# Silu attention: queries and keys turned by transposing DMAs instead of TensorE and VectorE

## The chip, the cores and the metric

The program runs on one core of a Trainium2 chip. The metric is the device time of one execution, in microseconds (us); the number given for a kernel is the median of its runs. Names of engines: PE is TensorE, DVE is VectorE, ACT is ScalarE, POOL is GpSimd, and SP is SyncE, which here only issues DMAs.

## The reference, cut to what matters

The whole program is a stack of layers over 64 images of 1024 tokens (S) with 32 channels (C): two position-wise layers, an attention without softmax, an expert-choice layer, a softmax attention and a router layer. The change touches the third one alone, called Silu attention below:

```
q, k, v = silu(x @ Wq + bq), silu(x @ Wk + bk), silu(x @ Wv + bv)      # x is the layer-normed input
u = x @ Wu + bu
pos_attn = rel @ v                                                      # one Toeplitz matrix for all
scores = (q_h @ k_h.T) / sqrt(8);  scores = where(causal, scores * scores, 0)
self_attn = silu(scores) @ v_h                                          # 4 heads of 8 channels
a = layernorm(concat(self_attn, pos_attn)) * gamma + beta
out = relu((u * a) @ Wf + bf) + x
```

Queries and keys are kept as sums of bfloat16 parts (high, middle, low), so that a bf16 product with a contraction over 64 rows (8 slots of 8 channels) stands for the float32 product. Scores contract over those rows, so the parts have to lie with the channel on the partition, while the projection leaves them with the token on the partition: they must be turned.

## The kernel before, in words

The layer is a pipeline over images. A pass through the loop body is called a stage; in one stage five images are in work at different depths (`STAGES`): `prep` is the image being loaded, normalised, projected and split into parts, `next` is one image older, `own` is the image whose scores are computed, `prev` and `past` are finished and stored. Every engine walks the same 24 steps, n = 0 to 23, one for each unit of scores (a block of 128 keys against up to 512 queries for two heads), and each engine's program is written out by hand in that order: an instruction that waits holds up everything behind it on its engine. Twelve stages are unrolled in a hardware loop.

What the change and the prediction's steps touch:

- DVE, `split` (lines 1117 to 1143), at n = 16, 17, 22 and 23 of the image in `prep`: ten instructions that write `parts`, a bf16 tile of 128 tokens x (2 sides, 8 blocks of tokens, 4 heads, 8 slots, 8 channels). The tenth, line 1142, is the last DVE work of a stage.
- PE, `turn_parts` (lines 909 to 918), at n = 2, 3, 4 and 5 of the next stage (the image is then `next`): for each of k0, k1, q0 and q1 (keys and queries, each in two halves of two heads) eight 128x128 bf16 transposes against an identity matrix into a PSUM bank.
- DVE, `copy_parts` (lines 1060 to 1062), at n = 3, 4, 5 and 6: copies each bank to `kT` or `qT` in SBUF, two places each.
- PE, `scores` (lines 876 to 891), a stage later, reads `kT` and `qT`; unit n needs unit n - 2 read out of PSUM by DVE or ACT.
- DVE, `centre_x` (lines 1047 to 1050), at n = 4: waits for the load of `x_in` for the image in `prep`, then sums (line 1042) and centres (line 1044). POOL squares (line 750), DVE sums the squares (line 1054), POOL selects two score units (line 745) and makes the normalised image `xl` (lines 755, 757, 759). PE turns `xl` at n = 9 (line 931).
- SP, `body` (lines 714 to 721): for each stage first the load of `x_in` for the image in `prep` (line 719, 128 KB, two places), then the store of the result of `past` (line 712), which waits for DVE's `finish` (line 1099) at n = 1. So the load that belongs to one stage is issued behind the store of the stage before.

The PSUM uses other than scores share two banks in the order of `M_USES`; `M_PLACE` says at which n each comes. The four uses k0, k1, q0 and q1 are part of that list.

Of the kernel before, what the change touches and what calls it, by code (L numbers as in the profile page):

```python
# [7 lines left out]
BF16 = mybir.dt.bfloat16  # L8
# [396 lines left out]
def wait(eng, semaphore, value):  # L405

    if not isinstance(value, int) or value > 0:
# [4 lines left out]
B_UNROLL = 12  # L412
assert (B - 2 - B_LOOPED) % B_UNROLL == 0 and B_UNROLL % 4 == 0
U = 2 * C
M_USES = (("out", "past"), ("k0", "next"), ("k1", "next"), ("q0", "next"), ("q1", "next"), ("o0", "prev"), ("xlT", "prep"),
          ("o1", "prev"), ("qkv0", "prep"), ("qkv1", "prep"), ("pos", "next"), ("nT", "prev"), ("uT", "prev"))
M_PLACE = {0: ("out",), 2: ("k0",), 3: ("k1",), 4: ("q0",), 5: ("q1",), 7: ("o0",), 9: ("xlT",), 10: ("o1",), 11: ("qkv0",),
           13: ("qkv1",), 15: ("pos0",), 16: ("pos1",), 17: ("pos2",), 18: ("pos3",), 20: ("nT",), 21: ("uT",)}
M_OTHERS = ("qkv0", "qkv1", "out")

# [184 lines left out]
def silu_attention_layer(nc, t, kept):  # L605
# [3 lines left out]
    with ExitStack() as ctx:  # L609
        def sb(name, shape, dt=F32):  # L610
            return ctx.enter_context(nc.sbuf_tensor("b_" + name, shape, dt))
# [22 lines left out]
        qkv = sb("qkv", [P, 2, 3, J, C])  # L634
        left = sb("left", [P, 2, J, C])
        parts = sb("parts", [P, 2, J, H, SLOTS, D], BF16)
        qT = sb("qT", [P, 2, 2, S], BF16)
        kT = sb("kT", [P, 2, 2, S], BF16)
        v_pad = sb("v_pad", [P, 3, J, H, 32])
        sq = sb("sq", [P, SQ_RING, 2, HALF])  # L640
        wt = sb("wt", [P, RING, 2, HALF])
# [25 lines left out]
        def span(n):  # L667
# [13 lines left out]
        ln_step, ln_square, ln_var, xl_made, base_made = (  # L681
            sem("ln_step"), sem("ln_square"), sem("ln_var"), sem("xl_made"), sem("base_made"))
        qkv_made, split_step, v_made = sem("qkv_made"), sem("split_step"), sem("v_made")
        m_made, m_read = sem("m_made"), sem("m_read")
        scored, dve_read, act_squared = sem("scored"), sem("dve_read"), sem("act_squared")
        pool_squared, selected, weighed, summed = (
# [19 lines left out]
        @block.sync  # L706
        def _(sp):
            sp.dma_start(x_in[:, 0, :, :], image(src, 0)).then_inc(x_loaded[0], 16)

            def store(i):  # L710
                sp.wait_ge(result_made, i + 1)
                sp.dma_start(image(dst, i), result[:, :, :]).then_inc(stored, 16)

            def body(st):
                if "prep" in st.on:
                    q = st.image("prep")
                    if st.ref > B_FIRST:
                        wait(sp, base_made, q - 1)
                        sp.dma_start(x_in[:, st.place("prep", 2), :, :], image(src, q)).then_inc(x_loaded[st.place("prep", 2)], 16)
                if "past" in st.on:  # L720
                    store(st.image("past"))

            over_stages(sp, body)
            sp.wait_ge(stored, 16 * B)
# [127 lines left out]
        def _(pe):  # L852
# [5 lines left out]
            def body(st):  # L858
# [17 lines left out]
                def scores(n):  # L876
                    qc, kb, g = UNITS[n]
                    q0, m = span(n)
                    if n >= 2:
                        semaphore, value = scores_read(o, n - 2)  # L880
                        pe.wait_ge(semaphore, value)
                    else:
                        semaphore, value = scores_read(o - 1, N + n - 2)
                        wait(pe, semaphore, value)
                    if n == 0:
                        pe.wait_ge(m_read, st.shifted(len(M_USES) - len(M_OTHERS), M_READ[st.ref - 1, "q1"]))
                    u = st.place("own", 2)
                    for r in range(2):
                        rows = slice(64 * r, 64 * r + 64)
                        pe.matmul(p_s[n % 2][:, r, 0:m], kT[rows, u, g, kb * P:(kb + 1) * P], qT[rows, u, g, q0:q0 + m],  # L890
                                  start=True, stop=True).then_inc(scored, 1)

                def add_up(i, place, a):
# [11 lines left out]
                                        start=(a == FIRST_OF[qc]), stop=(a == LAST_OF[qc]), tile_position=(0, 32 * h),  # L905
                                        skip_group_check=True)
                    ins.then_inc(summed, 1)

                def turn_parts(name):
                    side, g = int(name[0] == "k"), int(name[1])  # L910
                    if name == "k0":
                        arrived(split_step, 10 * nx + 10)
                    at = seat(name)[:, :].bitcast(BF16)
                    for j in range(J):
                        ins = pe.transpose(at[:, j * P:(j + 1) * P],
                                           parts[:, side, j, 2 * g:2 * g + 2, :, :].rearrange("p h s d -> p (h s d)"),
                                           ident16[:, :])
                    ins.then_inc(m_made, 1)

                def turn_o(qc):  # L920
                    arrived(o_copied, 2 * p + 1 + qc)
# [67 lines left out]
                for n in range(N):  # L989
                    if "own" in st.on:  # L990
                        scores(n)
                    for name in M_PLACE.get(n, ()):
                        if name in ("k0", "k1", "q0", "q1") and "next" in st.on:
                            turn_parts(name)
                        elif name in ("o0", "o1") and "prev" in st.on:
                            turn_o(int(name[1]))
                        elif name == "xlT" and "prep" in st.on:
                            turn_xl()
                        elif name in ("qkv0", "qkv1") and "prep" in st.on:
                            project_qkv(int(name[-1]))  # L1000
                        elif name[:3] == "pos" and "next" in st.on:
                            positions(int(name[-1]))
                        elif name == "nT" and "prev" in st.on:
                            turn_normed()
                        elif name == "uT" and "prev" in st.on:
                            project_u()
                        elif name == "out" and "past" in st.on:
                            project_out()
                    if n % 2:
                        a = (n - LAG - 4) // 2  # L1010
                        if a >= 0 and "own" in st.on:
                            add_up(o, st.place("own", 3), a)
                        if a < 0 and "prev" in st.on:
                            add_up(p, st.place("prev", 3), NG + a)
# [4 lines left out]
        def _(dve):  # L1019
# [5 lines left out]
            def body(st):  # L1025
# [31 lines left out]
                    dve.tensor_copy(xlT[:, st.place("prep", 4), :, :].rearrange("p a t -> p (a t)"),  # L1057
                                    bank("xlT")[:, 0:2 * P]).then_inc(m_read, 1)

                def copy_parts(name):  # L1060
                    to = kT if name[0] == "k" else qT
                    dve.tensor_copy(to[:, st.place("next", 2), int(name[1]), :], bank(name)[:, :].bitcast(BF16)).then_inc(m_read, 1)

                def copy_pos():
                    dve.tensor_copy(cat[:, st.place("next", 3), :, C:U],
                                    bank("pos")[:, 0:J * C].rearrange("p (j c) -> p j c", c=C)).then_inc(m_read, 1)
# [50 lines left out]
                def split(k):  # L1117
                    if k == 0:
                        dve.wait_ge(qkv_made, 2 * q + 2)
                        ins = dve.tensor_copy(part(0), qk)  # L1120
                    elif k == 1:
                        dve.wait_ge(split_step, 10 * q + 1)
                        ins = dve.tensor_tensor(rest, qk, part(0), ALU.subtract)
                    elif k == 2:
                        dve.wait_ge(split_step, 10 * q + 2)
                        ins = dve.tensor_copy(part(3), rest)
                    elif k == 3:
                        dve.wait_ge(split_step, 10 * q + 3)
                        ins = dve.tensor_tensor(rest, rest, part(3), ALU.subtract)
                    elif k == 4:  # L1130
                        dve.wait_ge(split_step, 10 * q + 4)
                        ins = dve.tensor_copy(part(5, Q), rest[:, 0:J * H, :])
                    elif k == 5:
                        ins = dve.tensor_copy(part(4, K), rest[:, J * H:2 * J * H, :])
                    elif k == 6:
                        ins = dve.tensor_copy(pair(0, 1), again(0, 0))
                    elif k == 7:
                        ins = dve.tensor_copy(pair(1, 2), again(1, 0))
                    elif k == 8:
                        ins = dve.tensor_copy(part(2, Q), part(3, Q))  # L1140
                    else:
                        ins = dve.tensor_copy(part(1, K), part(3, K))
                    ins.then_inc(split_step, 1)

                for n in range(N):
                    if "own" in st.on and n in ON_DVE:
                        read_scores(n)
                    if "past" in st.on and n == 1:
                        finish()
                    if "next" in st.on:  # L1150
                        if n == 3:
                            copy_parts("k0")
                        if n == 4:
                            copy_parts("k1")
                        if n == 5:
                            copy_parts("q0")
                        if n == 6:
                            copy_parts("q1")
                        if n == 19:
                            copy_pos()  # L1160
                    if "prev" in st.on:
                        if n == 3:
                            copy_o(0)
# [1405 lines left out]
```

## Time and profile before

| | us |
|---|---|
| median of 3 runs (lowest, highest) | 6068.95 (6066.87, 6073.85) |
| profiled execution: span from first to last instruction, the only time the profile gives for it | 6064.5 |
| Silu attention, first to last store of a result at even pace (60 stores, 441.9 to 2347.2) | 1905.3 |
| a stage where nothing disturbs it | 31.31 |

The profiled execution has no separate time of its own beside the span; the span is 4.45 us below the median, for what lies before the first and behind the last instruction. On the page, a slice row gives the busy share of an engine in 40 equal slices of the span (9 is 90% or more); Silu attention fills slices 3 to 16. Expert choice follows it, and the softmax attention fills the rest. In a timeline the columns are: start in us from the span's start, duration of the merged pieces, engine, line, operation, output and input, count, and in brackets the idle time ahead and what ended it.

### The profile page before, as it was taken

How to read it: one execution, taken by the hardware profiler on the slowest of the kernel's cores; microseconds unless marked ns; L12 is line 12 of the kernel's file. 1: busy time of each engine (PE TensorE's matmuls, PEld its weight loads, DVE VectorE, ACT ScalarE, POOL GpSimd, SP SyncE). 2: the span in 40 equal slices, each digit the busy share in tenths (PEclk: the TensorE clock that was granted, in tenths of full speed). 3: DMA queues.
4: the chain of work that ended last, by engine and by line, in shares of the span. 5: the costliest groups of instructions: out<-in, count | busy, mean ns of one | idle time of the engine just before them, and what ended most of it. 6: DMA issues, size and time to landing. Idle time of an engine off the chain costs nothing.

```text
span 6064.5 us, 145558 instructions
## 1 busy us (share of the span) xinstructions
PE 5411.5 (89%) x43064; PEld 2287.0 (38%) x43064; DVE 4920.5 (81%) x9311; ACT 4808.2 (79%) x8146; POOL 3146.1 (52%) x3711
## 2 busy tenths in 40 slices
PE   6679999999999999468999999999999999999997
PEld 5234444444444444352333333333333333333332
DVE  7857667667677676658999999999999999999995
ACT  1159989999899899315888888888888888888887
POOL 1147777777777777632444444444444444444443
PEclk9889999999999999777999999999999999999999
DMA  3010000000000000230000000000000000000000
GB/s 114 22 48 10 9 11 10 9 10 10 9 10 10 9 10 8 63 115 7 9 9 9 9 10 9 9 9 10 10 9 9 10 9 9 9 10 9 9 8 5
DMA packets 400111, 104.64 MB, mean 17 GB/s; under 512 B 348547, under 2 KB 398676, under 8 KB 398804
## 3 DMA queue, kind: packets, MB, share of 16 engines
q1 hardware_dynamic: 398163, 94.72, 7.2%
q8 instruction: 409, 6.70, 0.5%
q14 instruction: 387, 3.16, 0.2%
q10 hardware_dynamic: 1152, 0.05, 0.0%
HBM read 61.17 MB, written 33.56 MB: 16 GB/s over the span
## 4 chain that ended last, share of the span: by engine, by line
PE 25%; DVE 17%; issue 7%; POOL 3%; ACT 2%; DVEq 1%; ACTq 0%; POOLq 0%
DVE d_peaks L2355 13%; PE d_p_o L2193 8%; PE d_p_s L2180 5%; PE d_p_k L2205 4%; PE d_p_s L2293 2%; POOL d_rstd L1989 2%; PE d_p_s L2168 2%; ACT d_wt L2077 2%; PE d_p_s L2251 1%; PE d_p_s L2233 1%; PE d_p_s L2242 1%; DVE d_squares L2373 1%; DVE d_total L2365 1%; POOL d_xl L1993 1%; ACT d_answers L2073 1%
## 5 line engine op out<-in xcount | busy, mean ns | idle before, releaser
L2355 DVE TENSOR_REDUCE d_peaks<-d_p_k 128x1 f32<-128x512 f32 x4096 | 2576.9, 681 | 203.4 <-PE d_p_k L2205 167.9
L2077 ACT ACTIVATE d_wt<-d_p_s 128x512 f32<-128x512 f32 x4096 | 2214.7, 616 | 333.2 <-PE d_p_s L2180 326.7
L2205 PE MATMUL d_p_k<-d_kT,d_qT 64*128 64x512 bf16 x4096 | 1320.6, 387 | 122.4 <-DVE d_peaks L2355 118.9
L2180 PE MATMUL d_p_s<-d_qT,d_kT 64*128 64x512 bf16 x4096 | 1339.7, 384 | 11.3 <-issue 10.8
L830 ACT ACTIVATE b_wt<-b_sq 128x1024 f32<-128x1024 f32 (+3 forms) x1536 | 1240.5, 845 | 10.1 <-issue 10.1
L2193 PE MATMUL d_p_o<-d_wt,d_v_pad 128*32 128x512 f32 x8192 | 1095.3, 607 | 4.5 <-ACT d_o_sb L2082 3.8
L739 POOL TENSOR_TENSOR b_sq<-b_sq 128x1024 f32<-128x1024 f32 (+1 forms) x512 | 849.5, 1680 | 233.6 <-DVE b_sq L1037 233.6
L819 ACT ACTIVATE b_sq<-b_p_s 128x1024 f32<-128x1024 f32 (+2 forms) x1024 | 776.5, 758 | 183.8 <-PE b_p_s L890 177.7
L1037 DVE TENSOR_TENSOR b_sq<-b_p_s,bc_tri 128x1024 f32<-128x1024 f32 (+1 forms) x512 | 551.5, 1088 | 272.8 <-PE b_p_s L890 207.0
L2180 PEld LDWEIGHTS d_p_s<-d_qT,d_kT 64*128 64x128 bf16 x4096 | 330.6, 93 | 1067.7 <-ACT d_wt L2077 782.8
L2032 POOL TENSOR_TENSOR d_answers<-d_answers,d_mix 128x2048 f32<-128x2048 f32 x64 | 233.0, 3641 | 938.5 <-DVE d_mix L2456 938.5
L903 PE MATMUL b_p_o<-b_wt,b_v_pad 128*32 128x512 f32 (+2 forms) x6144 | 672.4, 510 | 1.5 <-ACT b_wt L830 1.0
L890 PE MATMUL b_p_s<-b_qT,b_kT 64*128 64x512 bf16 (+3 forms) x3072 | 503.2, 338 | 144.4 <-DVE b_sq L1037 120.1
L2205 PEld LDWEIGHTS d_p_k<-d_kT,d_qT 64*128 64x128 bf16 x4096 | 322.5, 93 | 427.6 <-DVE d_peaks L2355 360.4
L1982 POOL TENSOR_TENSOR d_square<-d_centred 128x256 f32<-128x256 f32 x128 | 78.3, 612 | 682.0 <-DVE d_centred L2368 682.0
L890 PEld LDWEIGHTS b_p_s<-b_qT,b_kT 64*128 64x128 bf16 x3072 | 137.7, 93 | 749.6 <-issue 262.2
L745 POOL TENSOR_SCALAR_AFFINE_SELECT b_sq<-b_sq 128x256 f32<-128x256 f32 x512 | 285.6, 561 | 207.4 <-ACT b_sq L819 186.0
L956 PE MATMUL b_p_m<-b_qkv,bc_rel 128*128 128x224 f32 (+7 forms) x1920 | 326.1, 312 | 0.0
L956 PEld LDWEIGHTS b_p_m<-b_qkv,bc_rel 128*128 128x128 f32 x1920 | 276.6, 190 | 37.6 <-issue 25.8
L2034 POOL TENSOR_TENSOR d_answers<-d_answers 128x1024 f32<-128x1024 f32 (+2 forms) x192 | 279.2, 1454 | 15.1
L2073 ACT ACTIVATE d_qT<-d_p_s 128x1024 bf16<-128x1024 bf16 x256 | 267.4, 1045 | 19.4 <-PE d_p_s L2261 15.7
L2193 PEld LDWEIGHTS d_p_o<-d_wt,d_v_pad 128*32 128x32 f32 x8192 | 161.4, 108 | 289.1 <-issue 268.6
(293 smaller groups left out, 7536.8 us busy)
## 6 DMA issues: line engine op xcount, KB each, us to landing
c_slots<-t SPq DMA_DIRECT2D x128, 128.0 KB, 2.5
a_xt<-in_x SPq DMA_DIRECT2D x4, 2048.0 KB, 15.1
a_w<-in_L_conv_W SPq DMA_DIRECT2D x64, 128.0 KB, 2.7
t<-a_rows SPq DMA_DIRECT2D x32, 256.0 KB, 2.4
b_x_in<-t SPq DMA_DIRECT2D x64, 128.0 KB, 2.7
t<-b_result SPq DMA_DIRECT2D x64, 128.0 KB, 2.2
t<-c_slots SPq DMA_DIRECT2D x64, 128.0 KB, 1.9
d_x_in<-t SPq DMA_DIRECT2D x64, 128.0 KB, 2.8
```

The source lines that it names most:

```text
L739: pool.tensor_tensor(at, at, at, ALU.mult).then_inc(pool_squared, 1)
L819: act.activation(sq[:, n % SQ_RING, :, 0:m], p_s[n % 2][:, :, 0:m], ACT.Square).then_inc(act_squared, 1)
L830: act.activation(wt[:, n % RING, :, 0:m], sq[:, n % SQ_RING, :, 0:m], ACT.Silu, scale=1.0 / D).then_inc(weighed, 1)
L890: pe.matmul(p_s[n % 2][:, r, 0:m], kT[rows, u, g, kb * P:(kb + 1) * P], qT[rows, u, g, q0:q0 + m], start=True, stop=True).then_inc(scored, 1)
L903: ins = pe.matmul(p_o[qc][32 * h:32 * h + 32, q0 - qc * HALF:q0 - qc * HALF + m], v_pad[:, place, kb, h, :], wt[:, (2 * a + h // 2) % RING ...
L956: ins = pe.matmul(at[:, n0 * C:(n0 + count) * C], rel[:, x0:x0 + P], v[:, m0:m0 + count, :].rearrange("p j c -> p (j c)"), start=(d == 0), ...
L1037: dve.tensor_tensor(sq[:, n % SQ_RING, :, 0:m], p_s[n % 2][:, :, 0:m], tri[:, 0:m].rearrange("p (r m) -> p r m", r=1).broadcast_to([P, 2, m]),
L2077: act.activation(wt[:, n % RING, :], tile(n)[:, :], ACT.Exp, scale=SCALE).then_inc(s_used, 1)
L2180: pe.matmul(seat(n)[:, :], kT[rows, win.slot("own"), h // 2, kb * P:(kb + 1) * P], qT[rows, win.slot("own"), h // 2, qc * HALF:(qc + 1) * ...
L2193: ins = pe.matmul(p_o[32 * h:32 * h + 32, :], v_pad[:, slot, kb, h, :], wt[:, (H * a + h) % RING, :], start=(kb == 0), stop=(kb == J - 1), ...
L2205: pe.matmul(free_bank((m, r))[:, :], qT[rows, slot, g, j * P:(j + 1) * P], kT[rows, slot, g, half * HALF:(half + 1) * HALF], start=True, s ...
L2355: dve.tensor_reduce(peaks[:, m, r:r + 1], bank((m, r))[:, :], X, ALU.max).then_inc(k_used, 1)
```

## The change

Transposes and copies by PE and DVE go. SP issues two transposing DMAs for each image, one for keys and one for queries, each from `parts` (128 partitions x 2048 bf16, 512 KB) to a place of `kT` or `qT`. They are issued behind the load and the store of their stage, and wait for the tenth instruction of `split`. `kT` and `qT` have three places and another order of their axes. PE's first scores of a stage wait for the DMAs of that image, and the first instruction of `split` waits for the DMAs of the image before. The four uses leave the list of the two PSUM banks.

```diff
-M_USES = (("out", "past"), ("k0", "next"), ("k1", "next"), ("q0", "next"), ("q1", "next"), ("o0", "prev"), ("xlT", "prep"),
+M_USES = (("out", "past"), ("o0", "prev"), ("xlT", "prep"),
           ("o1", "prev"), ("qkv0", "prep"), ("qkv1", "prep"), ("pos", "next"), ("nT", "prev"), ("uT", "prev"))
-M_PLACE = {0: ("out",), 2: ("k0",), 3: ("k1",), 4: ("q0",), 5: ("q1",), 7: ("o0",), 9: ("xlT",), 10: ("o1",), 11: ("qkv0",),
+M_PLACE = {0: ("out",), 7: ("o0",), 9: ("xlT",), 10: ("o1",), 11: ("qkv0",),
...
-        qT = sb("qT", [P, 2, 2, S], BF16)
-        kT = sb("kT", [P, 2, 2, S], BF16)
+        qT = sb("qT", [P, 3, J, 2, P], BF16)
+        kT = sb("kT", [P, 3, J, 2, P], BF16)
...
+            def turn_parts(q, u):
+                sp.wait_ge(split_step, 10 * q + 10)
+                sp.sem_inc(begun, 1)
+                for side, to in ((1, kT), (0, qT)):
+                    sp.dma_start(to[:, u].rearrange("p j g t -> p (j g) t"),
+                                 parts[:, side].rearrange("p j h s d -> p (j h s d)"), transpose=True).then_inc(parts_turned, 16)
+
             def body(st):
...
                 if "past" in st.on:
                     store(st.image("past"))
+                if "prep" in st.on:
+                    turn_parts(st.image("prep"), st.place("prep", 3))
...
                     if n == 0:
-                        pe.wait_ge(m_read, st.shifted(len(M_USES) - len(M_OTHERS), M_READ[st.ref - 1, "q1"]))
-                    u = st.place("own", 2)
+                        arrived(parts_turned, 32 * o + 32)
+                    u = st.place("own", 3)
                     for r in range(2):
                         rows = slice(64 * r, 64 * r + 64)
-                        pe.matmul(p_s[n % 2][:, r, 0:m], kT[rows, u, g, kb * P:(kb + 1) * P], qT[rows, u, g, q0:q0 + m],
+                        pe.matmul(p_s[n % 2][:, r, 0:m], kT[rows, u, kb, g, :], qT[rows, u, q0 // P:(q0 + m) // P, g, :],
                                   start=True, stop=True).then_inc(scored, 1)
...
-                def turn_parts(name):
-                    side, g = int(name[0] == "k"), int(name[1])
-                    if name == "k0":
-                        arrived(split_step, 10 * nx + 10)
-                    at = seat(name)[:, :].bitcast(BF16)
-                    for j in range(J):
-                        ins = pe.transpose(at[:, j * P:(j + 1) * P],
-                                           parts[:, side, j, 2 * g:2 * g + 2, :, :].rearrange("p h s d -> p (h s d)"),
-                                           ident16[:, :])
-                    ins.then_inc(m_made, 1)
...
-                def copy_parts(name):
-                    to = kT if name[0] == "k" else qT
-                    dve.tensor_copy(to[:, st.place("next", 2), int(name[1]), :], bank(name)[:, :].bitcast(BF16)).then_inc(m_read, 1)
...
                     if k == 0:
                         dve.wait_ge(qkv_made, 2 * q + 2)
+                        wait(dve, parts_turned, 32 * q)
                         ins = dve.tensor_copy(part(0), qk)
```

## Rows read from the trace of the kernel before

**Rows 1.** Page, slices of the span: busy tenths, TensorE's granted clock in tenths.

```profile
PE   6679999999999999468999999999999999999997
...
PEclk9889999999999999777999999999999999999999
```

**Rows 2.** Windows, Silu attention at even pace, then one undisturbed stage; columns first.

```profile
core 0: us, PE busy (x) PEld busy (x) DVE busy (x) ACT busy (x) POOL busy (x), PEclk, DMA share, GB/s
441.90:2347.20 1905.30, 1774.38 (x14396) 866.44 (x14396) 1331.37 (x2243) 1731.14 (x2479) 1451.36 (x1476) 0.97 0.06 10
...
1251.42:1282.73 31.31, 29.32 (x245) 14.41 (x246) 22.63 (x39) 29.29 (x43) 24.59 (x26) 1.00 0.06 10
```

**Rows 3.** Timeline of SP over one stage.

```profile
1251.42 0.39 SPq L712 DMA_DIRECT2D t<-b_result  x1
1252.01 0.43 SPq L719 DMA_DIRECT2D b_x_in<-t  x1
1282.73 0.39 SPq L712 DMA_DIRECT2D t<-b_result  x1
```

**Rows 4.** Timeline of DVE, the same stage and the last split of the next.

```profile
1247.24 0.22 DVE L1142 COPY b_parts<-b_parts 128x256 bf16<-128x256 bf16 x1
...
1250.84 0.41 DVE L1099 SCALAR_TENSOR_TENSOR b_result<-b_p_m,b_base 128x256 f32<-128x256 f32 x1
...
1252.96 0.41 DVE L1042 TENSOR_REDUCE b_total<-b_x_in 128x8 f32<-128x256 f32 x1
...
1258.67 0.68 DVE L1070 COPY b_o_sb<-b_p_o 128x512 f32<-128x512 f32 x1
...
1268.36 0.43 DVE L1120 CAST b_parts<-b_qkv 128x512 bf16<-128x512 f32 x1 [1.93 <-ACT b_qkv L835]
...
1278.56 0.22 DVE L1142 COPY b_parts<-b_parts 128x256 bf16<-128x256 bf16 x1
```

**Rows 5.** Timeline of POOL in that stage: selects, then the normalised image.

```profile
1254.47 0.94 POOL L745 TENSOR_SCALAR_AFFINE_SELECT b_sq<-b_sq 128x256 f32<-128x256 f32 x2
...
1257.49 0.61 POOL L759 TENSOR_TENSOR b_xl<-b_centred,b_rstd 128x256 f32<-128x256 f32 x1
```

**Rows 6.** Timeline of ACT in that stage: the square that the second select needs.

```profile
1254.23 0.61 ACT L819 ACTIVATE b_sq<-b_p_s 128x512 f32<-128x512 f32 x1
```

**Rows 7.** Timeline of PE in that stage: one turned half, the longest wait, the turned image.

```profile
1250.15 0.62 PE L915 MATMUL b_p_m<-bc_ident,b_parts 128*128 128x128 bf16 x8
...
1258.81 0.39 PE L890 MATMUL b_p_s<-b_qT,b_kT 64*128 64x512 bf16 x2 [1.34 <-DVE b_sq L1037]
1259.25 0.41 PE L931 MATMUL b_p_m<-bc_ident,b_xl 128*128 128x128 f32 x2
```

**Rows 8.** Groups by line, 700 to 2300 us (49 to 50 stages): the removed work.

```profile
L915 PE MATMUL b_p_m<-bc_ident,b_parts 128*128 128x128 bf16 x1568 | 123.9, 223 | 1.3
...
L1062 DVE COPY b_qT<-b_p_m 128x1024 bf16<-128x1024 bf16 x99 | 67.5, 682 | 1.1 <-PE b_p_m L915 1.1
...
L1062 DVE COPY b_kT<-b_p_m 128x1024 bf16<-128x1024 bf16 x98 | 66.7, 680 | 2.3 <-PE b_p_m L915 2.3
```

**Rows 9.** DMA issues: count, KB each, median us from issue to landing.

```profile
b_x_in<-t SPq DMA_DIRECT2D x64, 128.0 KB, 2.7
...
bc_hankel<-pos_ext SPq DMA_DIRECT2D x1, 512.0 KB, 3.4
```

**Rows 10.** Windows (columns as in rows 2): a stage of 32.95 us, its dip and sum.

```profile
1090.00:1094.00 4.00, 2.24 (x14) 0.55 (x14) 3.17 (x6) 4.00 (x5) 3.92 (x4) 0.91 0.02 4
1094.00:1098.00 4.00, 4.00 (x23) 1.64 (x19) 1.67 (x3) 2.86 (x6) 2.86 (x4) 0.66 0.00 0
...
sum 32.95, PE 30.87 PEld 14.91 DVE 22.47 ACT 29.39 POOL 24.63; mean PE 3.86 PEld 1.86 DVE 2.81 ACT 3.67 POOL 3.08
```

**Rows 11.** Windows around the turn of the hardware loop.

```profile
1211.00:1215.00 4.00, 2.66 (x13) 2.02 (x13) 1.23 (x1) 1.79 (x2) 1.35 (x2) 0.72 0.03 10
1215.00:1219.00 4.00, 4.00 (x34) 2.15 (x36) 2.96 (x5) 2.47 (x3) 2.84 (x2) 0.50 0.22 35
```

More of the change, by code:

```diff
@@ L683, in silu_attention_layer @@
         qkv_made, split_step, v_made = sem("qkv_made"), sem("split_step"), sem("v_made")
+        parts_turned = sem("parts_turned")
         m_made, m_read = sem("m_made"), sem("m_read")
@@ L992, in body @@
                     for name in M_PLACE.get(n, ()):
-                        if name in ("k0", "k1", "q0", "q1") and "next" in st.on:
-                            turn_parts(name)
-                        elif name in ("o0", "o1") and "prev" in st.on:
+                        if name in ("o0", "o1") and "prev" in st.on:
                             turn_o(int(name[1]))
@@ L1149, in body @@
                         finish()
[L1150 to L1160, printed above, removed]
+                    if "next" in st.on and n == 19:
+                        copy_pos()
                     if "prev" in st.on:
```

## The prediction

> **What bounds the kernel now.** I read the page's slices first: Silu attention fills slices 3 to 16, PE stands at 9 in all of them and its granted clock at 9 [rows 1]. The windows then say what a stage costs. Over 60 stores the layer takes 1905.3 us, 32.29 a stage, with PE busy 93% and ACT 91% (1774.38 and 1731.14 of 1905.30), DVE only 70% [rows 2]. An undisturbed stage is 31.31 us from store to store [rows 3], with PE busy 29.32 and ACT 29.29 [rows 2]. So neither engine alone sets the pace: both have 2.0 us of slack, and what matters is the loop of waits that closes a stage.
>
> I followed that loop in the timelines. Call T0 the end of the last split, 1247.24 + 0.22 = 1247.46, and the next one 1278.56 + 0.22 = 1278.78 [rows 4]. Between them DVE starts on x_in at 1252.96 [rows 4], T0 + 5.50; POOL ends xl at 1257.49 + 0.61 = 1258.10 [rows 5]; PE turns xl at 1259.25 [rows 7], held not by xl but by its wait of 1.34 for DVE's read of unit 7 just ahead. From there to the next T0 are 19.53 us, in which nothing is changed.
>
> Of the 59 intervals between the 60 stores, 35 are 31.2 to 31.4 us, as in [rows 3], and 16 are 32.8 to 33.0, as in [rows 10], about every third; 8 lie at the turns of the hardware loop. The 32.95 of one long stage is a matter of the clock: behind the wait PE works 4 us at a mean granted clock of 0.66, between its two levels of 2.4 and 1.2 GHz [rows 10], while in the stage of 31.31 the mean clock is 1.00 [rows 2]. Each dip costs 32.95 - 31.31 = 1.64.
>
> **What goes.** PE loses 4 x 8 transposes. One half takes 0.62 us [rows 7], four 2.5; by groups, 123.9 us over 49 stages, 2.53 [rows 8]. DVE loses four copies of 0.68, 2.7 us a stage [rows 8]. Both lie between T0 and unit 9. What is gained is less than either. Without the copies DVE would have read unit 7 over 1 us earlier, but xl is then late next: its second select waits for ACT's square of unit 5, which ends at 1254.23 + 0.61 = 1254.84 [rows 6]; the selects end at 1255.41 [rows 5], and everything up to xl's 1258.10 stands behind them whenever x_in came. ACT works without a pause there, so this square hardly moves. PE's turn of xl can come 0.14 behind xl (as the unit behind DVE's read, which ended by 1258.67, starts at 1258.81 [rows 4, 7]), at 1258.24 for 1259.25. The most the change can give is thus 1.0 us a stage, some 60 us in all.
>
> **What is added and moved.** Two transposing DMAs of 512 KB an image, 1 MB in 31 us, in place of a stretch that moves 10 GB/s at a DMA share of 0.06 [rows 2]. Three things wait for them. PE's first scores wait a whole stage later: free unless they take 31 us. The first split waits at n = 16, which DVE reaches at 1268.36 [rows 4], T0 + 20.9: free up to 20.9 us. The third is not a wait that the diff writes, but SP's order. The load of x_in now follows in SP's program behind the store of its stage and is issued 0.6 us after it, at 1252.01 for use at 1284.28 (1252.96 + 31.31) [rows 3, 4], 32 us ahead. After the change the transposing DMAs of a stage stand between, and they wait for T0. The load can leave SP only when T0 has passed and both are issued, and its bytes are queued behind theirs. DVE wants x_in at T0 + 5.50, or with two copies fewer ahead of it at T0 + 4.14. Behind the waiting DVE instruction stand the reads of units 6 and 7, so PE and ACT stop too.
>
> Let L be the time from T0 until x_in has landed. From DVE's start on x_in to the end of xl are 1258.10 - 1252.96 = 5.14 us, with no spare part: centre, square, selects, sum, power and product follow on one another. When x_in comes late a stage is L + 5.14 + 0.14 + 19.53 = L + 24.81. It reaches the present 31.31 at L = 6.50; below L = 5.5 the full 1.0 is gained. The new price is counted from there, and all hangs on L.
>
> L has three terms: SP's wake, 0.17 (result written at 1251.25, store issued at 1251.42 [rows 3, 4]); the pair of transposing DMAs; the load itself, 2.7 from issue to landing [rows 9]. The pair is not in the trace. From below: if only the issues hold SP, as in plain DMAs, 2 x 0.43 [rows 3], and L = 3.7, fully hidden. From above: plain packets. In the even stretch a DMA share of 0.06 on 16 engines over 1905 us is 1829 us of packets for 19.05 MB, which by the code lie in runs of 128 bytes (32 channels in float32): 148,800 packets, 12.3 ns each [rows 2]. Neighbouring elements of a turned row come from different partitions, so a run can be as short as one element of 2 bytes: 524,288 x 12.3 / 16 = 403 us a pair. Between ends so far apart I take the nearest row, the one plain DMA of the same size: 512 KB, 3.4 us to landing [rows 9], and two in succession 6.8, with the load behind them. L = 0.17 + 6.8 + 2.7 = 9.67.
>
> The Trainium skill ("Advanced Engine Details and Errata", X-Bar Transpose (TRN2)) says transposing DMAs are as fast as regular ones, 350 to 400 GB/s. By that an estimate for the pair is 2.6 to 3.0 us and L some 5.7, hidden. Another page speaks against the change: "VectorE: DVE Perf Modes", The three transpose paths, gives 1309 ns for a 128x128 bf16 block by DMA and 390 by TensorE. Done one after another, the 32 blocks would be an estimated 42 us and a stage 69. No row here shows a transposing DMA; for TensorE the trace has eight in 0.62 us, far under the page's price.
>
> **The sum.** With L = 9.67 a stage is 34.48. PE's work falls to 26.8, so it idles over 7 us a stage, 3 to 4 of them in one piece ahead of xl. Such a piece lowers the clock: at the loop's turn the windows around a stall (PE busy 2.66 of 4.00) show 0.72 and then 0.50 [rows 11]. So I count the 1.64 in every stage: 36.1. The 35 plain stages gain 4.8 each, 168; the 16 that have the dip 3.2, 52; the 8 at the loop's turns, part of whose stall covers the load, 3, 24; three stages at the ends another 9. Together +253 on the span of 6064.5: 6317.5, and with the 4.45 us between span and median about 6322. I say 6320.
>
> **The rivals.**
> 1. *Hidden, faster.* The pair takes under 2.6 us and L is at most 5.5. For it: DMA engines stand at 0.06 [rows 2], and DVE asks for x_in only at T0 + 4.1. Against it: even one plain DMA of this size takes 3.4 [rows 9]. A stage becomes 30.3, 59 x 1.0 saved, about 6009; 5980 if the shorter wait also ends the 16 dips (26 us).
> 2. *Hidden, but the clock gives it back.* PE idles 30.3 - 26.8 = 3.5 us a stage instead of 2.0, and the dip of 1.64 comes to the 35 or so stages that are free of it: +57 against -59, about 6067. This decides once the idle lies in one piece.
> 3. *The turned halves leave in small pieces.* Halfway by ratio between 256-byte rows and single elements is about 23 bytes; with 32, 32,768 x 12.3 ns / 16 = 25 us a pair. L = 28, a stage 52.9 + 1.64 and the layer +22.2 x 62: about 7445. Here DVE's wait in the first split is still covered, as it moves with xl. For it: transposing breaks every run; against: nothing but a plain-copy comparison. With single elements a stage takes over 400 us and the program some 30,000.
>
> **How the numbers follow.** Late x_in at the plain-copy price 0.47, its own range from 6175 (pair 4.3: the second costs only what 512 KB take at the slope between the two DMAs of [rows 9], 0.7 us for 384 KB) to 6730 (twice the price); rival 1 0.22; rival 2 0.06; rival 3 0.22, and 0.03 for single elements. A measurement of this kernel tells 0.2%, 12 us, from no change. Faster is rival 1, 0.22; the same rival 2, 0.06; slower the rest, 0.72. The range takes in rivals 1 and 2 and the likeliest case to well over its double price: 5990 to 6950, leaving out most of rival 3.
>
> **What the changed profile would show.** If I am right: DVE idle ahead of the sum over x_in and ended by its DMA, some 5 us a stage; PE's turn of xl waiting for POOL; the load of x_in issued just behind the transposing DMAs and soon after T0; no wait in the first split nor ahead of the first scores; a granted clock below 1 in every stage; stages near 36 us. Wrong if DVE never waits for x_in (rival 1 or 2, told apart by the clock's dips), or if the transposing DMAs occupy SP or the DMA engines for over 15 us (rival 3).

## The result and the profile after

The changed kernel takes 6252.68 us (median of 4 runs, 6247.34 to 6257.47) against 6067.91 for the kernel before in the same comparison: a ratio of 1.0305, 95% interval [1.0292, 1.0317]. Its profiled execution has a span of 6255.5 us, 191 more than the 6064.5 of before.

The page's slices, to set beside [rows 1], show where: Silu attention now lasts from slice 3 into slice 16 of a longer span, PE stands at 8 in place of 9 up to slice 15, and its clock at 8 or 9.

```profile
span 6255.5 us, 140722 instructions
...
PE   5668888888888888666999999999999999999997
...
PEclk9879989899889898876999999999999999999999
```

The windows of the even stretch (columns as in [rows 2]) say the same in sums: PE is busy 85% where it was 93%, ACT 84% where it was 91%, and the mean granted clock is 0.90 for 0.97. DMA traffic is four times what it was.

```profile
457.00:2500.00 2043.00, 1732.70 (x12320) 772.54 (x12324) 1169.88 (x1980) 1711.22 (x2442) 1428.59 (x1457) 0.90 0.24 39
```

One stage in the order of its waits. SP's timeline, to set beside [rows 3]: with T0 at 1328.61 (the last split, below) it issues keys, then queries, then the load of x_in, then the store. Each transposing DMA holds SP for 1.75 and 2.91 us, so the load leaves 5.0 us behind T0, where before it left 32 us ahead of its use.

```profile
1328.70 1.75 SPq L719 DMA_TRANSPOSE b_kT<-b_parts  x1
1330.50 2.91 SPq L719 DMA_TRANSPOSE b_qT<-b_parts  x1
1333.62 0.48 SPq L727 DMA_DIRECT2D b_x_in<-t  x1
1334.36 0.42 SPq L713 DMA_DIRECT2D t<-b_result  x1
```

DVE's timeline, beside [rows 4]: it is through with the copies of its step at 1333.0 and then stands idle 3.17 us, until x_in has landed and it starts at T0 + 7.56.

```profile
1328.39 0.22 DVE L1136 COPY b_parts<-b_parts 128x256 bf16<-128x256 bf16 x1
...
1336.17 0.42 DVE L1039 TENSOR_REDUCE b_total<-b_x_in 128x8 f32<-128x256 f32 x1 [3.17 <-DMA b_x_in<-t]
...
1338.11 2.35 DVE L1034 TENSOR_TENSOR b_sq<-b_p_s,bc_tri 128x1024 f32<-128x1024 f32 x2
```

PE's timeline, beside [rows 7]: it waits for DVE's reads of units 6 and 7, then for POOL's normalised image, and comes out of these waits slow. The pair of 512 columns takes 0.61 us there, for 0.39 in [rows 7].

```profile
1339.38 0.61 PE L900 MATMUL b_p_s<-b_qT,b_kT 64*128 64x512 bf16 x2 [2.01 <-DVE b_sq L1034]
1340.52 0.61 PE L900 MATMUL b_p_s<-b_qT,b_kT 64*128 64x512 bf16 x2 [0.53 <-DVE b_sq L1034]
1341.45 0.66 PE L930 MATMUL b_p_m<-bc_ident,b_xl 128*128 128x128 f32 x2 [0.33 <-POOL b_xl L769]
```

The windows over these us show the clock, beside [rows 10]: 0.80 while PE waits, 0.50 (all at 1.2 GHz, the lower of its two levels) in the 4 us behind, 0.84, and only then 1.00. From T0 to T0 the mean granted clock lies between 0.79 and 0.95 in every one of 62 stages; in the kernel before it was 1.00 in 36 of 61.

```profile
1336.60:1340.60 4.00, 1.46 (x16) 0.53 (x14) 3.25 (x5) 2.68 (x4) 3.23 (x6) 0.80 0.00 0
1340.60:1344.60 4.00, 3.67 (x16) 0.98 (x17) 1.08 (x3) 3.09 (x5) 4.00 (x3) 0.50 0.00 0
1344.60:1348.60 4.00, 4.00 (x24) 1.57 (x22) 2.15 (x4) 3.74 (x6) 3.11 (x5) 0.84 0.00 0
1348.60:1352.60 4.00, 3.93 (x30) 1.94 (x28) 1.93 (x3) 3.56 (x6) 3.28 (x4) 1.00 0.00 0
```

Over the whole stretch, the waits (engine, line, what was waited for: total us, times, longest) put a number on it: 59 waits for x_in, 213.5 us, 3.6 a stage. No wait for the transposing DMAs is among them.

```profile
DVE b_total L1039 <- DMA b_x_in<-t: 213.5, 59, 5.3
PE b_p_s L900 <- DVE b_sq L1034: 213.4, 169, 4.2
...
POOL b_square L760 <- DVE b_centred L1041: 181.6, 59, 4.8
```

The DMA issues (count, us to landing), beside [rows 9], give the price that the trace before lacked; the queue's line gives the pieces: 664,403 packets where the kernel before had 398,163, 2080 more for each of the 128 transposing DMAs, that is 2048 rows of 256 bytes and 32 others.

```profile
q1 hardware_dynamic: 664403, 161.85, 13.5%
...
b_x_in<-t SPq DMA_DIRECT2D x64, 128.0 KB, 2.8
...
b_kT<-b_parts SPq DMA_TRANSPOSE x64, 4.7
b_qT<-b_parts SPq DMA_TRANSPOSE x64, 5.0
```

### The profile page after: what moved, and what is told of

It reads as the page before. It is cut to its first block, busy times and chain, and to the rows that moved or that the text cites. A ratio compares the mean times of both kernels' runs of the same rounds, so it can differ in the third digit from the quotient of the medians.

```text
span 6255.5 us, 140722 instructions
## 1 busy us (share of the span) xinstructions
PE 5397.0 (86%) x41016; PEld 2197.8 (35%) x41016; DVE 4766.4 (76%) x9055; ACT 4812.7 (77%) x8146; POOL 3143.4 (50%) x3711
## 3 DMA queue, kind: packets, MB, share of 16 engines
q1 hardware_dynamic: 664403, 161.85, 13.5%
## 4 chain that ended last, share of the span: by engine, by line
PE 24%; DVE 16%; issue 7%; POOL 3%; ACT 2%; DVEq 1%; ACTq 0%; POOLq 0%
DVE d_peaks L2340 12%; PE d_p_o L2178 7%; PE d_p_s L2165 5%; PE d_p_k L2190 4%; PE d_p_s L2278 2%; POOL d_rstd L1974 2%; ACT d_wt L2062 1%; PE d_p_s L2153 1%; PE d_p_s L2236 1%; PE d_p_s L2218 1%; PE d_p_s L2227 1%; DVE d_squares L2358 1%; DVE d_total L2350 1%; POOL d_xl L1978 1%; ACT d_answers L2058 1%
## 5 line engine op out<-in xcount | busy, mean ns | idle before, releaser
L900 PE MATMUL b_p_s<-b_qT,b_kT 64*128 64x512 bf16 (+3 forms) x3072 | 536.9, 356 | 315.5 <-DVE b_sq L1034 231.5
L913 PE MATMUL b_p_o<-b_wt,b_v_pad 128*32 128x512 f32 (+2 forms) x6144 | 722.3, 544 | 1.0 <-ACT b_wt L840 1.0
```

The source lines that it names most:

```text
L900: pe.matmul(p_s[n % 2][:, r, 0:m], kT[rows, u, kb, g, :], qT[rows, u, q0 // P:(q0 + m) // P, g, :], start=True, stop=True).then_inc(scored, 1)
L913: ins = pe.matmul(p_o[qc][32 * h:32 * h + 32, q0 - qc * HALF:q0 - qc * HALF + m], v_pad[:, place, kb, h, :], wt[:, (2 * a + h // 2) % RING ...
```

## The experiments

Lateness below is the time from T0 to DVE's start on x_in, and medians are over 58 stages, worked out from the timelines as in the prediction. For the kernel before it is 5.50 (DVE's own pace; x_in has long landed), for the changed kernel 8.2. A stage is 31.4 and 34.7 by median, 32.30 and 35.07 by mean.

**1. The load ahead of both transposing DMAs.**

```diff
-                if "past" in st.on:
-                    store(st.image("past"))
-                if "prep" in st.on:
-                    turn_parts(st.image("prep"), st.place("prep", 3))
+                if "next" in st.on:
+                    turn_parts(st.image("next"), st.place("next", 3))
+                if "past" in st.on:
+                    store(st.image("past"))
```

> The changed kernel with one thing moved: SP issues the load of x_in ahead of the two transposing DMAs of the image before, not behind them, so it leaves a stage early again. Theory A (the late load is the whole loss): VectorE's wait for x_in (213 us in the even stretch) goes to about 0, a stage falls from 35.1 us to between 30.3 and 31.9, and the program to between 6009 and 6067. Theory B (1 MB of DMA traffic a stage slows engines or program fetch): the wait for x_in goes but stages stay above 34, the program above 6200. Theory C (taking work from TensorE lowers its clock by itself): the wait goes, a dip of the clock stays in every stage, about 31.9 a stage and 6060 to 6070.

Measured: 6024.32 us, ratio to before 0.9933 [0.992, 0.9947]. The wait for x_in is gone, a stage is 30.90 by median. The loss of 185 us is gone, and some 42 more: about 227 us against the changed kernel hang on the order of SP's program. B and C fall; the clock is below 1 in 18 of 61 stages, fewer than the 25 of the kernel before. The edit also puts the store behind the pair; experiment 7 tells the two apart. SP's timeline of this version shows the load issued a stage ahead again (at 1231.60, for use at 1262.13), and the windows a clock of 0.98 beside a DMA share as high as in the changed kernel:

```profile
1225.97 1.62 SPq L719 DMA_TRANSPOSE b_kT<-b_parts  x1
1227.64 2.88 SPq L719 DMA_TRANSPOSE b_qT<-b_parts  x1
1230.78 0.62 SPq L713 DMA_DIRECT2D t<-b_result  x1
1231.60 0.48 SPq L727 DMA_DIRECT2D b_x_in<-t  x1
```

```profile
441.90:2300.00 1858.10, 1650.98 (x12514) 758.74 (x12510) 1257.84 (x2008) 1716.46 (x2481) 1448.83 (x1476) 0.98 0.26 44
```

**2. The kernel before, with the load held until T0.**

```diff
                         wait(sp, base_made, q - 1)
+                        sp.wait_ge(split_step, 10 * q)
+                        sp.sem_inc(begun, 1)
```

> The kernel before, TensorE and VectorE still turning, with one wait more: SP holds the load of x_in until the last split of the image before is done, as in the changed kernel, but with no transposing DMAs ahead of it. Theory A, with its point of decision at 6.5 us from the last split to the landing: 0.2 + 2.8 = 3.0 us is early enough, so 6068 within 12. If lateness as such costs (no slack at all), about 3 us a stage, 6200 or more.

Measured: 6069.6 us, ratio 1.0002 [0.9993, 1.0011]. A load that is issued at T0 but has nothing ahead of it costs nothing that shows: lateness has a threshold. In SP's and DVE's timelines, with T0 at 1245.74, the load leaves 0.23 us behind T0, and DVE starts on x_in at T0 + 5.51, at its own pace and without a wait.

```profile
1245.97 0.38 SPq L721 DMA_DIRECT2D b_x_in<-t  x1
```

```profile
1245.52 0.22 DVE L1144 COPY b_parts<-b_parts 128x256 bf16<-128x256 bf16 x1
1251.25 0.41 DVE L1044 TENSOR_REDUCE b_total<-b_x_in 128x8 f32<-128x256 f32 x1
```

**3. The kernel before, with two transposing DMAs that nobody reads, behind the load.**

```diff
+            def turn_idle(q):
+                sp.wait_ge(split_step, 10 * q + 10)
+                sp.sem_inc(begun, 1)
+                for side in (1, 0):
+                    sp.dma_start(idle[:, side].rearrange("p j g t -> p (j g) t"),
+                                 parts[:, side].rearrange("p j h s d -> p (j h s d)"), transpose=True).then_inc(parts_turned, 16)
...
+                if "next" in st.on:
+                    turn_idle(st.image("next"))
                 if "past" in st.on:
```

> The kernel before, TensorE and VectorE still turning, and beside it the same two transposing DMAs of each image into a tile that nobody reads, issued behind the load of x_in, so that nothing but the first split (21 us later) waits for them. Theory A: 6068 within 12, no wait for x_in. Theory B (traffic slows the engines or program fetch): slower by 100 us or more. A small loss, under 40 us, would be a share of B.

Measured: 6072.99 us, ratio 1.0012 [1.0003, 1.0021]. The extra DMAs, 67 MB, cost between 2 and 13 us in all; as a cause of a loss of 185 their traffic is out.

**4. Plain DMAs in place of the transposing ones.**

```diff
-                    sp.dma_start(to[:, u].rearrange("p j g t -> p (j g) t"),
-                                 parts[:, side].rearrange("p j h s d -> p (j h s d)"), transpose=True).then_inc(parts_turned, 16)
+                    sp.dma_start(to[:, u].rearrange("p j g t -> p (j g t)"),
+                                 parts[:, side].rearrange("p j h s d -> p (j h s d)")).then_inc(parts_turned, 16)
```

> The changed kernel with plain 512 KB DMAs in place of the transposing ones, same order and sizes; it leaves out the turning, so queries and keys are multiplied unturned. Tells what transposing itself costs. Theory A makes the time 62 us for each us of lateness of x_in. If a plain 512 KB DMA within SBUF costs what the one from DRAM did (3.4 us to landing, two in succession), lateness is 9.7 for 8.2 and the time about 6340; if it is cheaper than a transposing one by 1 us each, about 6130.

Measured: 6060.27 us, ratio 0.9987 [0.9978, 0.9996]. Neither figure that was expected is met. Lateness falls by 2.3 us to 5.9 (median), and the gain of 192 us is more than 62 for each of these, because most of the dips of the clock go too: 35 of 61 stages stand at 1.00, and these take 30.9 us. SP's timeline shows why x_in is earlier: a plain 512 KB DMA holds SP 0.5 us, not 1.9 to 2.6.

```profile
1245.50 0.48 SPq L719 DMA_DIRECT2D b_kT<-b_parts  x1
1246.03 0.60 SPq L719 DMA_DIRECT2D b_qT<-b_parts  x1
1246.85 0.60 SPq L727 DMA_DIRECT2D b_x_in<-t  x1
```

```profile
b_kT<-b_parts SPq DMA_DIRECT2D x64, 512.0 KB, 2.9
b_qT<-b_parts SPq DMA_DIRECT2D x64, 512.0 KB, 4.0
b_x_in<-t SPq DMA_DIRECT2D x64, 128.0 KB, 4.0
```

The load now leaves early but lands 4.0 us behind its issue, for 2.8 behind the transposing ones: with plain DMAs the time goes by behind its issue, with transposing ones ahead of it. The two kinds also differ in their pieces, 2080 packets for 144 of the plain DMA (128 of them rows of 4096 bytes), so this run does not tell whether SP is held by the turning or by the number of pieces.

**5. TensorE's wait filled with work that nobody needs.**

```diff
+                    for _ in range(8 if n == 7 else 0):
+                        for r in range(2):
+                            rows = slice(64 * r, 64 * r + 64)
+                            pe.matmul(p_s[n % 2][:, r, 0:m], kT[rows, u, kb, g, :], qT[rows, u, q0 // P:(q0 + m) // P, g, :],
+                                      start=True, stop=True)
```

> The changed kernel, load of x_in still late, with TensorE's wait filled: the matmul pair of unit 7 is done nine times over instead of once (the same result each time, 8 x 0.3 = 2.4 us of work that nobody needs), where TensorE otherwise waits for x_in's consequences. Theory A+clock (of the 2.8 us that a stage lost, some 1.5 are the granted clock falling to 0.5 behind that wait): the dips go or shrink, the stretch behind the turned image falls from 20.2 to about 18.7 us, the program gets faster with more work, to 6160 to 6190. Rival (the 1.5 us are waits or traffic, not the clock): 6253 or slower.

Measured: 6186.01 us, ratio to before 1.0197 [1.0183, 1.0211]; the changed kernel has 1.0305. More work, 67 us less time. The clock of the even stretch rises from 0.90 to 0.95, and the stretch behind the turned image (DVE's copy of it to the next T0) falls from 20.2 to 19.7 by median, in 17 of 60 stages to below 19 (18.66 in an undisturbed stage of before). Not all of the 67 us is the clock's: DVE also starts on x_in 0.24 us earlier by mean, some 14 us in all, for a reason that is not shown. The part behind xl is 0.82 a stage by mean, some 49 us. The filling does not end the dips everywhere: 16 of 62 stages keep a clock of 1.00 and take 32.4 us by median, 37 have 0.95 and take 34.0, and 1.5 of the difference is that stretch (18.65 for 20.13). One stage of each kind, below the windows of the whole stretch:

```profile
457.00:2500.00 2043.00, 1825.12 (x13736) 826.34 (x13732) 1216.03 (x2048) 1765.15 (x2531) 1477.77 (x1505) 0.95 0.23 40
...
1473.38:1505.75 32.37, 29.01 (x232) 13.38 (x228) 20.16 (x35) 29.24 (x43) 24.94 (x26) 1.00 0.23 42
1538.97:1572.83 33.86, 30.48 (x232) 13.95 (x228) 20.25 (x34) 29.43 (x43) 24.55 (x26) 0.95 0.22 40
```

**6. A third transposing DMA ahead of the load.**

```diff
-                for side, to in ((1, kT), (0, qT)):
-                    sp.dma_start(to[:, u].rearrange("p j g t -> p (j g) t"),
+                for side, to in ((1, kT), (0, qT), (0, None)):
+                    sp.dma_start((idle[:, :] if to is None else to[:, u]).rearrange("p j g t -> p (j g) t"),
```

> The changed kernel with a third transposing DMA of 512 KB (the queries once more, into a tile that nobody reads) ahead of the load of x_in. Theory A with a slope of one: lateness goes from 8.2 us by what one more DMA holds SP, some 2.5, to 10.7, and the time by 62 x 2.5 = 155 to about 6400. Rival (the loss is not in the order of the queue): 6253 within 30.

Measured: 6414.1 us, ratio 1.0573 [1.0557, 1.0589]. Lateness 10.83, 2.6 more than in the changed kernel; 161 us more, 61 for each us of lateness, close to one us for each of the 63 loads that stand behind a split. The waits of this kernel, 52 for 323.3 us up to 2400 us of the span, are 6.2 a stage:

```profile
DVE b_total L1040 <- DMA b_x_in<-t: 323.3, 52, 7.8
```

**7. The load between keys and queries.**

```diff
+                if "next" in st.on:
+                    turn_parts(st.image("next"), st.place("next", 3), ((0, qT),))
                 if "past" in st.on:
                     store(st.image("past"))
                 if "prep" in st.on:
-                    turn_parts(st.image("prep"), st.place("prep", 3))
+                    turn_parts(st.image("prep"), st.place("prep", 3), ((1, kT),))
```

> The changed kernel with the load of x_in issued between the two transposing DMAs, behind keys and ahead of queries. Theory A with its point of decision at about 6.5 us: lateness 0.2 + 1.9 + 2.8 to 4 is 5 to 6, just early enough, so nearly as fast as with the load ahead of both: 6024 to 6080. Rival (each transposing DMA ahead of the load costs its share from the first on): halfway, about 6140.

Measured: 6043.16 us, ratio 0.9959 [0.9945, 0.9973]. Lateness 5.8, a stage 30.89 by median. DVE still waits for x_in in nearly every stage, 1.4 us, and the program is 19 us slower than experiment 1. The store leaves as late as in the changed kernel (6.23 us behind T0 by median, 6.21 there) and the loss is gone all the same, so it is the load's place that matters and not the store's:

```profile
DVE b_total L1042 <- DMA b_x_in<-t: 77.9, 56, 2.9
```

The lateness series, 5.8, 5.9, 8.2, 10.8, gives 6043, 6060, 6253 and 6414 us: no loss against the kernel before at 5.8 and 5.9 (19 and 36 us against experiment 1, whose lateness is 4.3), 61 us for each us from 8.2 on, and more, 80 to 90, from 5.9 to 8.2, where the dips of the clock come in as well. No run stands between 5.9 and 8.2.

**8. The load ahead, and POOL's normalised image ahead of the select of unit 5.**

```diff
-                    if "own" in st.on and n - 1 in SELECTED:
-                        select(o, n - 1)
                     if "prep" in st.on and n == 6:
                         normalise()
+                    if "own" in st.on and n - 1 in SELECTED:
+                        select(o, n - 1)
```

> The version with the load ahead of both transposing DMAs, and GpSimd makes the normalised image ahead of the two selects of units 4 and 5's second half of the step, that is, ahead of the select of unit 5. Theory (that select, waiting for ScalarE's square of unit 5, is what holds the normalised image and so the stage at 30.9): the image comes 0.6 us earlier, a stage about 0.5 shorter, 5990 to 6005. Rival (ScalarE, busy 29.1 of 30.9, is the bound by now): 6024 within 10.

Measured: 6012.03 us, ratio 0.9906 [0.9891, 0.9921], the fastest of all. The theory half fell, and the rival's 6024 within 10 is not met either: the image comes 0.5 us earlier (5.84 for 6.34 behind DVE's start on x_in), but a stage stays at 30.88. What went are the longer stages: in experiment 1 twelve of the intervals from T0 to T0 outside the loop's turns are 31.4 to 32.1, with a clock of 0.95, here all but one are 30.9, and the clock of the stretch is 0.99. PE no longer waits for POOL there; in each stage it now waits 0.3 us for ACT's projected values (60 times; 48 in experiment 1, 3 in the changed kernel):

```profile
457.00:2300.00 1843.00, 1634.59 (x12497) 752.05 (x12497) 1258.64 (x2005) 1709.02 (x2475) 1429.09 (x1474) 0.99 0.26 44
```

```profile
PE b_p_m L955 <- ACT b_qkv L845: 17.7, 60, 0.3
```

ACT is busy 93% in that window; that it is what holds 30.88 was not tested. The stages at full clock take 30.9 in experiments 1, 4 and 7 too.

## Why the prediction was right, step by step

- *The loop of waits that closes a stage, and that the load's place behind the transposing DMAs is what decides:* right, by experiments 1, 2, 6 and 7. The sum ran L + 5.14 + 0.14 + 19.53 + 1.64 = 36.1. Measured by median: 8.2 to x_in, 4.98 to the end of xl, and 1.42 + 20.2 from there over DVE's copy of the turned image to the next T0, where 0.14 + 19.53 + 1.64 = 21.31 had stood. Together 34.8. The signs came as named, smaller: DVE waits 3.6 us a stage for x_in (some 5 forecast), and a stage is 34.7 (near 36).
- *L = 9.67:* the mis-sized term. It took the pair as two 3.4 us in succession, each to its landing. In fact SP is held 1.9 and 2.6 us (medians) and goes on before they land (4.7 and 5.0 behind their issues). The load leaves 5.3 us behind T0 by median and needs 2.8, 8.1 together, and 8.2 is measured at DVE: it lands about 1 us behind the pair, not a whole 2.7. The pair itself took the 6.8 us that were forecast, but by luck: two plain DMAs in succession, from which the price was taken, take 4.5 (experiment 4, 1245.50 to 1246.03 + the median 4.0).
- *The threshold at 6.5 and the slope of one:* right as far as tested. Lateness of 5.8 and 5.9 leaves a stage at 30.9 and 31.1, and beyond 8.2 the price is 61 us for a us; that the threshold lies at 6.5, and not elsewhere between 5.9 and 8.2, no run shows.
- *The dip of the clock in every stage, 1.64:* right in kind and about in size (20.2 for 18.69 by median, 1.5). That it comes of the wait is borne out by experiment 5, in which the same wait, filled with work, leaves 16 stages without a dip, and these are 1.6 shorter than those with one.
- *The sum, 253:* of the 191 us between the spans 164 lie in the 59 intervals that I summed to 244 (the 51 outside the turns are 34.9 by mean, 1.2 shorter than forecast, which is 62 of the difference; the turns of the loop, given 24, took 7). The ends of the layer took more than my 9: to its last store the layer is 180 us longer. The last 11 us lie behind it, in layers that the change does not touch, and are not explained.
- *First scores and first split wait for nothing:* right; neither stands among the waits.
- *Rival 1, hidden, 6009:* its condition, a pair under 2.6 us, failed. With the load ahead its gain came, at 6024 less than forecast: xl stayed at T0 + 10.65 as I had said, and the copy of the turned image ends 0.9 us earlier, but the stretch from there to T0 is 0.4 longer (19.08 for 18.66, stages at full clock), so a stage gained 0.4, not 1.0, and the rest came from fewer dips. PE waits 0.3 us for ACT's projected values in that stretch; that this is the cause was not tested.
- *Rival 2, the clock gives the gain back:* wrong. In experiments 1 and 8 PE idles over 3 us a stage, but in waits of 0.3 to 0.9 by mean, and the clock is 0.98 and 0.99, higher than before.
- *Rival 3, small pieces:* wrong. The packets are rows of 256 bytes.
- *A reading of [rows 1]:* 9 in all slices holds up to slice 15; in slice 16, where the layer ends, PE stands at 4 and its clock at 7. Nothing in the sum rests on it.

I had set two rules of the Trainium skill beside the rows. "Advanced Engine Details and Errata", X-Bar Transpose (TRN2), has transposing DMAs as fast as regular ones: here 512 KB took 4.7 to 5.0 us to landing for 2.9 to 4.0 plain, and held SP four times as long. "VectorE: DVE Perf Modes", The three transpose paths, has 1309 ns for a 128x128 block by DMA: here the 32 blocks of a pair took 6.8 us from the first issue to the last landing (1328.70 to 1330.50 + the median 5.0), 0.21 us a block, so the price of one block cannot be multiplied by the number of blocks in a DMA.

## What to carry to other kernels

A DMA that is moved onto a queue costs first what stands behind it there: list the instructions that the queue's engine issues next, and ask by how much each was early. Put what the next stage needs first ahead of what waits for this stage to end; here that order was worth about 227 us, and turned a loss of 3% into a gain of 0.7%. Price a wait on TensorE with the clock behind it, not by its length alone.

## What had not been expected of the hardware

- A transposing DMA of 512 KB holds SP 1.9 us, or 2.6 behind another (medians of 64), a plain one between the same tiles 0.5. The time is not lost twice: a load behind the plain ones is issued sooner but lands later after its issue (4.0 us for 2.8).
- In experiment 1, DVE's centring of x_in takes 1.42 us by mean, 0.43 in the kernel before and in the changed one. In experiment 1 it starts while POOL's product is still running, in all 61 stages, and ends 0.27 to 0.29 us behind it; this is read from the trace, not tested. It is not the whole reason why the copies that DVE was spared did not make xl earlier: there POOL's second select waits 0.28 us more for ACT's square, and experiment 8, with the image ahead of that select, made xl 0.5 us earlier.

The two timelines, DVE's and POOL's, and POOL's select:

```profile
1262.58 1.45 DVE L1041 SCALAR_TENSOR_TENSOR b_centred<-b_total,b_x_in 128x256 f32<-128x256 f32 x1
```

```profile
1260.00 3.75 POOL L749 TENSOR_TENSOR b_sq<-b_sq 128x1024 f32<-128x1024 f32 x2 [1.34 <-DVE b_sq L1034]
...
1265.36 0.41 POOL L755 TENSOR_SCALAR_AFFINE_SELECT b_sq<-b_sq 128x256 f32<-128x256 f32 x1 [0.28 <-ACT b_sq L829]
```
